# Normalising the next round's rows at the beginning of a half, in the attention over the batch

## What was changed

In the phase that attends over the batch, the stage "normalise" (the back group's rows of the next round) comes first in a half, ahead of the front group's "project" and "split". Before, it came behind them and behind "turn_probs". The other three attentions keep their order. No instruction is added, removed or resized; only VectorE has instructions in this stage.

```diff
         def half(back, b, front, f):
+            if by_position:
+                yield "normalise", back, b + 1
             yield "project", front, f
             yield "keep", front, f
             yield "load", front, f + 1
             yield "split", front, f
             yield "turn_probs", back, b
-            yield "normalise", back, b + 1
+            if not by_position:
+                yield "normalise", back, b + 1
             yield "weigh", back, b
             yield "turn", back, b + 1
             yield "bias", front, f
```

## The computation

```python
hn = layernorm(x, ln1_w, ln1_b)
qkv = hn @ in_proj_w.T + in_proj_b
q, k, v = jnp.split(qkv, 3, axis=-1)
...
scores = jnp.einsum('sbnd,tbnd->bnst', q, k) / np.sqrt(HEAD_DIM)
scores = jnp.where(causal[None, None], scores, -jnp.inf)
probs = jax.nn.softmax(scores, axis=-1)
attn = jnp.einsum('bnst,tbnd->sbnd', probs, v).reshape(s, b, h)
attn = attn @ out_proj_w.T + out_proj_b
x1 = x + attn
```

## The kernel as it stood

| | |
|---|---|
| time, median of 3 (lowest to highest) | 1671.7 us (1666.22 to 1672.33) |
| the profiled execution | 1669.47 us |
| its span in the profile | 1667.7 us |
| TensorE, share of the span in which it is busy | 94% |
| VectorE, ScalarE, GpSimd | 68%, 58%, 36% |
| TensorE's share of the chain that ended last | 87% |
| VectorE's share of that chain | 7% |
| work of `ffn0a` in the trace | about 178 to 265 us of the span |

### One profiled run, no edit

One profiled execution on the slowest core, in us unless ns is written; L12 is line 12 of the kernel. 1 busy time (PEld: TensorE's weight loads), 2 busy tenths in 40 slices (PEclk: granted clock), 3 DMA queues, 4 the chain that ended last, 5 costly groups with the idle time before them and its releaser, 6 DMA issues.

```text
span 1667.7 us, 47402 instructions
## 1 busy us (share of the span) xinstructions
PE 1564.3 (94%) x16995; PEld 1255.3 (75%) x17010; DVE 1131.3 (68%) x2700; ACT 966.8 (58%) x1894; POOL 598.7 (36%) x611
## 2 busy tenths in 40 slices
PE   7989678998899999999999999999999898899998
PEld 5655565776488888888888888888887676676676
DVE  5666475565677877778777777877774776786444
ACT  4545354333577777777767777776776233454432
POOL 3431463114444343534434343342531433442000
PEclk9989898998899999999999999999999899998999
DMA  2120112004354545445454544545443101012000
GB/s 47 33 74 1 45 39 92 20 24 110 78 128 126 128 127 132 116 122 132 122 126 126 129 121 122 132 122 131 117 110 73 29 21 47 17 31 98 19 20 18
DMA packets 101457, 137.82 MB, mean 83 GB/s; under 512 B 26808, under 2 KB 71097, under 8 KB 100854
## 3 DMA queue, kind: packets, MB, share of 16 engines
q1 hardware_dynamic: 100356, 136.10, 31.6%
q10 hardware_dynamic: 1010, 0.48, 0.1%
HBM read 46.97 MB, written 10.49 MB: 34 GB/s over the span
## 4 chain that ended last, share of the span: by engine, by line
PE 87%; DVE 7%; ACT 2%; issue 1%; DMA 1%; SPq 1%; POOL 0%; POOLq 0%; DVEq 0%; ACTq 0%
PE xattn_ps_b L2243 13%; PE xattn_ring L2220 12%; PE xattn_ps_o L2258 12%; PE xattn_ring L2208 5%; PE xattn_ring L2204 5%; PE ffn1m_y_ps L1114 4%; PE ffn0m_y_ps L1114 4%; PE ffn1m_hid_ps L1104 3%; PE ffn0m_hid_ps L1104 3%; PE xattn_ring L2270 2%; DVE attn_nmax L575 1%; PE ffn1a_ps L724 1%; PE xattn_ps L724 1%; PE attn_ps L724 1%; PE ssm_pj L1481 1%
## 5 line engine op out<-in xcount | busy, mean ns | idle before, releaser
L2099 DVE TENSOR_REDUCE xattn_part_max<-xattn_ring 128x1 f32<-128x400 f32 (+1 forms) x1024 | 518.2, 567 | 171.3 <-PE xattn_ring L2220 163.3
L2009 ACT ACTIVATE xattn_expo<-xattn_ps_b 128x512 f32<-128x512 f32 (+1 forms) x832 | 442.8, 603 | 105.7 <-PE xattn_ps_b L2243 102.3
L2243 PE MATMUL xattn_ps_b<-xattn_q_block,xattn_k_block 104*128 104x256 f32 (+1 forms) x1664 | 343.6, 301 | 2.3 <-DVE xattn_q_block L2111 1.5
L2220 PE MATMUL xattn_ring<-xattn_k_hi,xattn_q_bd_r 128*128 128x400 f32 (+1 forms) x1024 | 320.9, 374 | 3.1 <-DVE xattn_part_max L2099 3.1
L2243 PEld LDWEIGHTS xattn_ps_b<-xattn_q_block,xattn_k_block 104*128 104x128 f32 (+1 forms) x1664 | 280.2, 186 | 42.2 <-issue 18.3
L1919 POOL TENSOR_TENSOR xattn_k_lo<-xattn_k_full,xattn_k_hi 128x400 fp32r<-128x400 f32 (+1 forms) x128 | 133.5, 1043 | 494.3 <-ACT xattn_k_full L1981 489.5
L2258 PE MATMUL xattn_ps_o<-xattn_expo,xattn_v 128*32 128x128 f32 x6656 | 208.3, 274 | 0.0
L2258 PEld LDWEIGHTS xattn_ps_o<-xattn_expo,xattn_v 128*32 128x32 f32 x6656 | 173.9, 110 | 26.5 <-issue 21.8
L2220 PEld LDWEIGHTS xattn_ring<-xattn_k_hi,xattn_q_bd_r 128*128 128x128 f32 x1024 | 171.1, 190 | 24.5 <-issue 15.4
L2208 PE MATMUL xattn_ring<-xattn_w_kv,xattn_c 128*128 128x128 f32 (+1 forms) x832 | 114.4, 276 | 0.0
L2208 PEld LDWEIGHTS xattn_ring<-xattn_w_kv,xattn_c 128*128 128x128 f32 (+1 forms) x832 | 105.3, 188 | 10.7 <-issue 0.9
(11 more groups left out here) (435 smaller groups left out, 2561.2 us busy)
## 6 DMA issues: line engine op xcount, KB each, us to landing
xattn_k_block<-xattn_k_hi SPq DMA_DIRECT2D x256, 100.1 KB, 2.2
xattn_k_block<-xattn_k_hi SPq DMA_DIRECT2D x256, 100.0 KB, 2.2
xattn_c<-ctxT SPq DMA_DIRECT2D x31, 800.5 KB, 4.0
xattn_k_block<-xattn_k_lo SPq DMA_DIRECT2D x128, 100.1 KB, 2.2
xattn_k_block<-xattn_k_lo SPq DMA_DIRECT2D x128, 100.0 KB, 2.2
ffn0m_w<-moe_w SPq DMA_DIRECT2D x2, 1024.0 KB, 7.1
ffn1m_w<-moe_w SPq DMA_DIRECT2D x2, 1024.0 KB, 7.8
xattn_x<-x SPq DMA_DIRECT2D x16, 64.0 KB, 2.1
```

The costliest lines, as they stand in the source:

```text
L2009: nc.scalar.activation(expo[n % EXPOS][0:kn, half * 512:half * 512 + 512], ps_b[0:kn, h % SCORES], ACT.Exp).then_inc(exp_ready, 1)
L2099: nc.vector.tensor_reduce(part_max[:, j, c:c + 1], src[:, 0:CK[c][1]], AX.X, ALU.max).then_inc(first_max, 1)
L2220: nc.tensor.matmul(dst[:, 0:w], q_bd_r[par][:, j * Q:(j + 1) * Q], k_hi[:, a:a + w], start=True, stop=True).then_inc(first_in_psum, 1)
L2243: m = nc.tensor.matmul(ps_b[0:kn, h % SCORES, blk % 2 * BC:(blk % 2 + 1) * BC], k_block[par][:, blk, k0:k0 + kn], q_block[par][:, blk * BC ...
```

## A guess before measuring

TensorE bounds the kernel, but hand-overs set a half in this phase. Six times 1.12 us is 6.7 us at most, taken as 6 us off, giving 1665.7 us, 8 times in 10 between 1661 and 1670.

## Timing with the edit

Run time went down by 0.5%.

| | before | after |
|---|---|---|
| time, median (lowest to highest) | 1672.01 us (1666.22 to 1674.52), 4 runs | 1661.62 us (1660.41 to 1662.80), 4 runs |
| ratio, with its 95% interval | | 0.995 (0.9931 to 0.9968) |
| span of the profiled execution | 1667.7 us | 1661.0 us |
| from the first half's maxima to the last half's, in the attention over the batch | 71.70 us | 63.40 us |
| one steady half of it | 10.48 us | 9.16 us |

The account below looks back on a forecast made before the run.

Parts of the forecast that it names:

- TensorE's wait of 1.12 us a half: Attention over the batch, before the second row transpose: TensorE's idle 1.12 us goes and the scores move up by it.
- Some kinds of VectorE's operations are held up by GpSimd and others are not: GpSimd's key spreads hold up VectorE's normalisations (1.95 us, median 0.34), but not the value split beside the first spread.
- GpSimd might be held up by some tenths in turn: At the normalisations' new place, beside GpSimd's short copies: GpSimd itself may be delayed by some tenths of a us.
- The allowance that took 6.7 us down to 6: Gain over six stages: 6.7 us at most, taken as 6; the prediction names no separate reason.
- The second spread was to be the next limit: GpSimd's second key spread, due at 211.24 us, about where scores would then begin (211.22); should cost little.
- The phase's end passes on: End of the attention over the batch: passes straight on to the experts, which wait for its rows; no separate size.
- the gain of a half: Each half with the stage: 1.12 us, TensorE's wait, counted six times, 6.7 us at most, taken as 6.
- The way to a slower kernel: Normalisations stay behind both spreads, value split waits until about 211.6; halves end 0.8 us later, 1677 us; no own chance.

## Review

### Why the prediction was right, and what it sized too small

**The cause.** In the attention over the batch a half took 10.48 us and takes 9.16 us. In the old order VectorE's normalisations were issued while GpSimd ran its two key spreads of 1.9 us, and one that takes 0.34 us alone took 1.95 us: it was held until the second spread ended (it ended at 211.33 us, the spread at 211.24). The second tile's rows came late, and TensorE sat idle for 1.12 us with the mask and the scores behind them. In the new order the four normalisations run ahead of the spreads (the last of them ends 0.15 us into the first). That the spreads, and not the place in the order, cost the time is shown by a kernel in the old order whose spreads wrote only one eighth from the second round on: its steady halves took 9.16 us (1662.99 us for the kernel, beside 1669.72 us before), and with the new order and the same short spreads they took 9.16 us too.

**What the prediction said, step by step.**

- TensorE's wait of 1.12 us a half for the second tile's rows goes: right. After the change both transposes follow each other with no wait.
- Some kinds of VectorE's operations are held up by GpSimd and others are not: right. The normalisations (`tensor_scalar`, one input, from SBUF to SBUF) were held; the value split (`tensor_tensor`, one input in PSUM and a mask in SBUF) takes 0.69 us beside a spread. The Trainium skill, "SBUF — State Buffer", section "Who interferes with whom", has it that VectorE's `tensor_scalar` can run in a mode that takes the port pair shared with GpSimd, exclusively and for a whole instruction, and that an operation with at most one SBUF input outside those modes does not contend. The trace agrees with both, with the 1.95 us and the 0.69 us; that it is the ports which hold the normalisations no run here shows.
- GpSimd might be held up by some tenths in turn: not so. Its four instructions for the residual took 1.31 us from the first one's start to the first spread's start, beside four normalisations, against 1.30 us without them. The allowance that took 6.7 us down to 6 was not needed for this.
- The second spread was to be the next limit, at about where the scores would begin, and to cost little: right about the place, and about the cost in the steady halves. In one of them it ended at 209.39 us, the scores began at 209.13, and they ran without a wait; with short spreads in the new order a half was no shorter, so it is no limit there. In the first half it is one: TensorE waits 0.69 us for it ahead of the second tile's scores.
- The phase's end passes on: right, with noise of later phases on it. In the two profiles the experts' first product begins 8.55 us earlier (269.33 against 277.88) and the second 7.87 us (286.77 against 294.64), and the program ends 6.7 us earlier: the second layer's cross-attention took 890.4 us after the change and 888.8 before. The kernel with the new order and short spreads, its phase as long (63.39 against 63.40 us), had a span of 1658.2 against 1661.0 us, and there the cross-attention took 887.8 us.

**The term that was mis-sized** is the gain of a half. The prediction counted TensorE's wait, 1.12 us, six times, called that the most there could be, and took 6 us; measured were 1.32 us in a steady half, so the 6.7 us was no upper bound. TensorE's wait is not all that goes. With the rows of both tiles there, the two transposes take 0.44 us together, where each took 0.33 us alone: 0.22 us more. And the first of the six halves is not like the others: before the change TensorE waited 0.29 and 1.79 us there, and after it 0.69 us, for the second key spread. It gave about 1.6 us: the first two halves together went from 20.95 us (192.16 to 213.11) to 18.00 us (191.90 to 209.90), of which the second has the usual 1.32. So 5 x 1.32 + 1.6 is 8.2 us, and the phase measured 8.30.

The time of 1665.7 us was 4 us above the measured median of 1661.62 us, which lies just inside the range of 1661 to 1670, and the measured ratio of 0.995 stands on the border between "within 0.5%" (given 0.77) and "faster" (given 0.2). About 2.3 us of the miss is the mis-sized term; the scatter of single runs can make the rest, since the kernel before took 1666 to 1675 us, the lower times at the higher mean granted clocks. Why a run falls into the one or the other was not settled.

**The way to a slower kernel**, that GpSimd would win every turn and leave normalisations behind both spreads with the value split behind them, did not come about. The first normalisation took 0.47 us, 0.13 more than alone, and each of the four had its turn between two of GpSimd's short copies.

**Two parts of the change alone** show that both of its halves were needed for the phase. With only the rows for TensorE moved, VectorE was still held (2.50 us for the two that stayed), its division and maxima came late, and a half took 9.61 us. The kernel took 1661.76 us, which the scatter of runs doesn't tell from the whole change's 1661.62; its phase was 3.0 us longer. With only the rows for the residual moved, TensorE still waited 0.87 us, a half took 10.25 us, and the kernel took 1671.05 us beside 1669.72 us before.

### What to carry to other kernels

When an operation of VectorE has a few durations that are much longer than its median, lay them beside GpSimd's instructions: if each ends when one of those ends, the cost is the place beside them, not the operation. Put such operations where GpSimd has only short instructions or none; an operation like the value split here, which reads PSUM and ran at its 0.69 us beside a spread, can stand beside the long ones. Of two tiles' work that a later engine needs back to back, count the pipelining as well as the wait (0.22 of 1.32 us here). And where a run of the whole program scatters by more than the gain, decide by the length of the phase.

### What the runs showed of the hardware

- A held normalisation ended 0.08 to 0.09 us after the end of the GpSimd instruction that held it (210.80 against 210.72 and 212.56 against 212.47), though alone it takes 0.34 us.
- Four normalisations between four short GpSimd instructions cost GpSimd 0.01 us in all (1.31 against 1.30 us), where I had expected some tenths. Of the four, two took 0.13 to 0.14 us more than alone (0.47 and 0.48 us).
- In two profiles (the old order with short spreads, and only the kept rows moved) the granted clock fell to its lower level, 1.2 GHz, for some microseconds in the first halves of the phase, while TensorE waited 1.79 and 1.54 us for its rows. The kernel before had the same wait of 1.79 us in the same place, with TensorE as little busy around it (0.21 us of 2 us), and its clock stayed up; what makes the difference is open. In the first of the two profiles the halves up to the second maxima took 21.31 us (192.98 to 214.29) in place of the 20.95 us of the kernel before, although the second of the two had become 1.3 us shorter: about 1.7 us for some 7 us at the lower level.
